# A new order of the stages in all five programs of an eight-core transformer kernel

**Profiler page.** The page is one execution under the profiler, slowest core; times in us unless marked ns, Lnnn a source line. Parts: engine busy times, 40 slices in busy tenths (PEclk is TensorE's granted clock), DMA queues, the critical chain, the costliest instruction groups (busy, mean ns, idle before and its releaser), DMA issues.

```text
span 170.3 us, 5028 instructions; the slowest of 8 cores (168.4 to 170.3 us)
## 1 busy us (share of the span) xinstructions
PE 140.6 (83%) x1970; PEld 103.1 (61%) x1974; DVE 123.9 (73%) x278; ACT 114.4 (67%) x218; POOL 94.9 (56%) x161
## 2 busy tenths in 40 slices
PE   2996679959778979777895978987967999998993
PEld 1353425734534646446674766865955999897982
DVE  6729875889794987999776785769894759875221
ACT  3435799897887677555589778685856567644930
POOL 1943642844885483827754449268355547644640
PEclk9999999999999999999999999999995699999999
DMA  5999999999950000005563000000000000001000
GB/s 105 289 327 305 253 354 267 418 258 330 228 194 2 4 0 4 0 0 141 204 212 131 4 4 0 4 0 6 4 0 0 4 2 4 11 22 35 4 31 31
DMA packets 6807, 17.84 MB, mean 105 GB/s; under 512 B 1832, under 2 KB 3368, under 8 KB 6016
## 3 DMA queue, kind: packets, MB, share of 16 engines
q1 hardware_dynamic: 6784, 17.52, 34.2%
HBM read 16.99 MB, written 0.52 MB: 103 GB/s over the span
## 4 chain that ended last, share of the span: by engine, by line
PE 47%; DVE 25%; issue 10%; ACT 9%; POOL 7%; DVEq 0%; ACTq 0%; POOLq 0%
PE bank L1054 6%; PE bank L1284 5%; PE bank L1456 5%; PE bank L1499 4%; DVE arena L1657 3%; PE bank L1397 3%; POOL arena L212 3%; PE bank L1227 3%; PE bank L1174 2%; PE bank L1098 2%; PE bank L1385 2%; PE bank L1254 2%; ACT arena L867 1%; POOL arena L715 1%; ACT arena L901 1%
## 5 line engine op out<-in xcount | busy, mean ns | idle before, releaser
L212 POOL TENSOR_TENSOR arena<-arena,half 128x1 f32<-128x1 f32 x16 | 12.2, 764 | 26.3 <-DVE arena L201 26.3
L1456 PE MATMUL bank<-arena,w1T 128*128 128x128 f16 x264 | 18.3, 233 | 0.0
L1456 PEld LDWEIGHTS bank<-arena,w1T 128*128 128x128 f16 x264 | 16.9, 105 | 0.6 <-issue 0.6
L229 ACT ACTIVATE arena<-xs,arena 128x256 f32<-128x256 f32 x16 | 9.6, 598 | 10.4 <-POOL arena L214 10.4
L707 POOL TENSOR_TENSOR arena<-arena 128x512 f16<-128x512 f32 (+1 forms) x12 | 12.0, 1019 | 6.1 <-ACT arena L991 6.1
L1499 PE MATMUL bank<-w2T,arena 128*128 128x256 f16 x132 | 15.4, 273 | 0.0
L1657 DVE TENSOR_REDUCE arena<-bank 128x8 f32<-128x512 f32 x16 | 10.7, 685 | 6.5 <-PE bank L1133 6.4
L723 POOL TENSOR_TENSOR arena<-arena 128x512 f16<-128x512 f32 x8 | 10.7, 1334 | 7.0 <-ACT arena L925 6.9
L1284 PE MATMUL bank<-arena,wA 128*128 128x128 f16 x192 | 12.4, 220 | 2.3 <-DVE arena L1776 1.6
L1054 PE MATMUL bank<-wA 128*128 128x512 f16 x36 | 11.7, 474 | 3.0 <-DVE ones_sum L1570 3.0
L979 ACT ACTIVATE arena<-bank,late 128x128 f32<-128x128 f32 x44 | 12.4, 373 | 2.1 <-PE bank L1456 1.5
(11 more groups left out here) (213 smaller groups left out, 384.3 us busy)
## 6 DMA issues: line engine op xcount, KB each, us to landing
arena<-in_w SPq DMA_DIRECT2D x3, 1024.0 KB, 10.8
arena<-in_Wq SPq DMA_DIRECT2D x3, 512.0 KB, 11.0
arena<-in_Wo SPq DMA_DIRECT2D x3, 512.0 KB, 12.0
arena<-in_w1T SPq DMA_DIRECT2D x1, 1408.0 KB, 7.1
arena<-in_w2T SPq DMA_DIRECT2D x1, 1408.0 KB, 7.3
halves<-in_halves SPq DMA_DIRECT2D x1, 1280.0 KB, 15.0
arena<-in_Cq SPq DMA_DIRECT2D x3, 384.0 KB, 12.7
arena<-in_Dq SPq DMA_DIRECT2D x3, 192.0 KB, 12.3
```

What stands on the lines that cost most here:

```text
L212: g.tensor_tensor(ln.rs[:, p, :], ln.ve[:, p, :], half[:, :], ALU.pow).then_inc(ln.rstd, 1)
L229: a.activation(dst, src, ACT.Identity, scale=ln.rs[:, p, :], bias=ln.sh[:, p, :]).then_inc(ln.xn, 1)
L1456: last = pe.matmul(bank[HID4[(p + c) % 2]][:, (j - j0) * P:(j - j0 + 1) * P], w1T[:, wp, k, j * P:(j + 1) * P], xT4[:, p, xp, k, :], start ...
```

**Timings so far.**

| what | value |
| --- | --- |
| time, median of 3 (lowest to highest) | 171.51 us (171.2 to 171.54) |
| the profiled execution: its own time / the span of its slowest core | 172.09 us / 170.3 us |
| busy, share of the span: PE, DVE, ACT, POOL | 83%, 73%, 67%, 56% |
| chain that ended last: PE, DVE, issue, ACT, POOL | 47%, 25%, 10%, 9%, 7% |
| PE busy in 0 to 20 us, 20 to 40, 40 to 60 | 14.13, 16.28, 17.10 us |
| PE busy in 100 to 120 us, 120 to 135, 135 to 150 | 17.08, 12.49, 14.74 us |
| mean share of the 16 DMA engines in 0 to 20, 20 to 40, 40 to 60 us | 0.90, 1.04, 0.48 |

**Reference program.**

```python
x = x + jnp.tanh(g_xattn[0]) * _L0_xattn_ref(_layernorm(x, axis=-1), ctx_512, ctx_512)
x = x + jnp.tanh(g_ffn[0]) * _L0_ffn_ref(_layernorm(x, axis=-1), L0_ffn_gate_w, L0_ffn_gate_b, L0_ffn_val_w, L0_ffn_val_b, L0_ffn_out_w, L0_ffn_out_b)
x = x + jnp.tanh(g_xattn[1]) * _L1_xattn_ref(_layernorm(x, axis=-1), ctx_512, L1_xattn_Wq, L1_xattn_w_kc_q, L1_xattn_w_kc_kv, L1_xattn_W_qr, L1_xattn_W_kr, L1_xattn_Wo)
x = x + jnp.tanh(g_ffn[1]) * _L1_ffn_ref(_layernorm(x, axis=-1), L1_ffn_gate_w, L1_ffn_gate_b, L1_ffn_bias, L1_ffn_w1, L1_ffn_b1, L1_ffn_w2, L1_ffn_b2)
```

**Modification.** Only the numbers in the five lists change; no stage, wait or instruction is added or taken away. Cut to the stages that the prediction speaks of, with the engine named by the functions around them:

```diff
@@ SyncE
-                (rows_in, (0, 1, 4)),
-                (keys_in, (2, 6)),
+                (rows_in, (0, 2, 4)),
+                (keys_in, (1, 6)),
...
@@ GpSimd
-                (rstd(g, ln3), (41, 44, 51, 54)),
+                (rstd(g, ln3), (43, 51, 52, 56)),
...
-                (l_clow(0), (59, 64, 68, 73)),
-                (l_clow(1), (61, 65, 69, 74)),
-                (rstd(g, ln4), (63, 70, 72, 77)),
-                (e_comb, (71, 75, 80, 84)),
+                (l_clow(0), (58, 64, 69, 73)),
+                (l_clow(1), (60, 65, 70, 74)),
+                (rstd(g, ln4), (63, 68, 72, 79)),
+                (e_comb, (71, 75, 81, 84)),
...
@@ ScalarE
-                (normalise(a, ln1, a_qh), (0, 2, 6, 9)),
-                (k_high, (1, 4)),
-                (a_qevac, (3, 7)),
+                (normalise(a, ln1, a_qh), (1, 4, 5, 12)),
+                (k_high, (0, 6)),
+                (a_qevac, (2, 7)),
...
@@ TensorE
-                (keep_warm, (0, 1, 2, 3, 4, 5, 6, 7, 8, 9, 10, 11, 12, 13, 14, 15, 16, 17, 18, 19, 20, 21, 22, 24, 25, 26, 27, 28, 29, 35, 37, 38, 39, 47, 49, 60)),
-                (a_trans, (23, 34, 50, 59)),
-                (a_pass1(0), (30, 41, 53, 73)),
+                (keep_warm, (0, 1, 2, 3, 4, 5, 6, 7, 8, 9, 10, 11, 12, 13, 15, 16, 17, 18, 19, 22, 23, 24, 29, 30, 31, 33, 34, 35, 37, 39, 48, 50, 51, 57, 58, 62)),
+                (a_trans, (14, 27, 43, 63)),
+                (a_pass1(0), (20, 32, 54, 76)),
...
@@ VectorE
-                (variance1, (4, 7, 16, 22)),
-                (a_qhigh, (8, 13, 25, 30)),
+                (variance1, (4, 10, 14, 23)),
+                (a_qhigh, (7, 17, 24, 33)),
                 (a_qnlow, (9,)),
-                (k_low, (10, 24)),
-                (a_keys_high, (11, 23)),
-                (a_max(0), (15, 26, 32, 42)),
+                (k_low, (5, 26)),
+                (a_keys_high, (11, 21)),
+                (a_max(0), (16, 25, 31, 43)),
...
-                (w1_low, (132, 142)),
+                (w1_low, (131, 148)),
...
-                (b2_rows, (184,)),
+                (b2_rows, (149,)),
...
-                (e_route, (170, 180, 190, 196)),
-                (w2_low, (160, 172)),
+                (e_route, (171, 180, 191, 196)),
+                (w2_low, (172, 185)),
```

More of the change, by code:

```diff
@@ L498, in _ @@
                 (context_in, (5,)),
-                (head_query, (10, 15, 19, 22)),
+                (head_query, (10, 15, 20, 22)),
                 (head_out, (11, 16, 21, 23)),
@@ L504, in _ @@
                 (bias_in, (13,)),
-                (rope_swapped, (20,)),
+                (rope_swapped, (19,)),
                 (rope_keys, (18,)),
@@ L751, in _ @@
-                (rstd(g, ln4), (63, 70, 72, 77)),
-                (e_comb, (71, 75, 80, 84)),
-                (e_low(0), (76, 81, 85, 88)),
-                (e_low(1), (78, 82, 86, 89)),
-                (e_low(2), (79, 83, 87, 90)))
+                (zero_corners, (2, 14, 20)),
+                (bias_zero, (0,)),
+                (rstd(g, ln1), (3, 4, 5, 9)),
+                (a_qnlow, (6, 10, 16)),
+                (zero_values, (7,)),
+                (a_values, (8, 12, 15, 23)),
+                (a_keys_late, (11, 17)),
@@ new lines, in _ @@
+                (bias_scale, (19,)),
+                (bias_parts, (21, 26, 27)),
+                (router_weights, (49,)),
+                (rstd(g, ln2), (18, 28, 29, 38)),
+                (f_rparts, (24, 31, 37, 40)),
+                (b2_scale, (22,)),
+                (f_xbias, (25, 34, 41, 47)),
+                (zero_blocks, (1, 13)),
+                (f_round, (36, 39, 45, 50)),
+                (l_keys, (33, 30, 35)),
+                (rstd(g, ln3), (43, 51, 52, 56)),
+                (l_values, (46, 42, 48)),
@@ L757, in _ @@
+                (b2_parts, (32, 44, 54)),
+                (l_plow(0), (53, 57, 61, 66)),
+                (l_plow(1), (55, 59, 62, 67)),
+                (l_clow(0), (58, 64, 69, 73)),
+                (l_clow(1), (60, 65, 70, 74)),
+                (rstd(g, ln4), (63, 68, 72, 79)),
+                (e_comb, (71, 75, 81, 84)),
+                (e_low(0), (76, 80, 85, 88)),
+                (e_low(1), (77, 82, 86, 89)),
+                (e_low(2), (78, 83, 87, 90)))
         @block.scalar
@@ L1028, in _ @@
-                (l_chigh(0), (103, 114, 123, 132)),
-                (l_chigh(1), (107, 116, 124, 134)),
[L1030 to L1037, removed]
@@ L1038, in _ @@
-                (e_high(0), (140, 149, 156, 162)),
-                (e_high(1), (142, 150, 160, 165)),
-                (e_high(2), (144, 152, 161, 166)))
+                (normalise(a, ln1, a_qh), (1, 4, 5, 12)),
+                (k_high, (0, 6)),
+                (a_qevac, (2, 7)),
+                (gates, (3,)),
+                (absolute_sum, (9, 16, 20)),
+                (a_nmax, (8, 14, 23, 38)),
+                (a_exps(0), (10, 18, 26, 41)),
+                (a_exps(1), (11, 19, 28, 42)),
@@ new lines, in _ @@
+                (a_exps(2), (13, 21, 29, 44)),
+                (a_exps(3), (15, 22, 32, 45)),
+                (a_oevac, (17, 25, 36, 51)),
+                (u_out, (24, 37, 55, 69)),
+                (v_out, (27, 39, 57, 71)),
+                (ternary_out, (33, 35, 40)),
+                (wa_high, (31, 43, 60, 73)),
+                (wb_high, (34, 50, 64, 77)),
+                (normalise(a, ln2, f_tr), (30, 47, 52, 62)),
+                (f_xevac, (46, 53, 61, 67)),
+                (f_silu(0), (48, 54, 63, 70)),
@@ new lines, in _ @@
+                (f_silu(1), (49, 56, 66, 75)),
+                (f_hevac, (59, 68, 76, 80)),
+                (l_keys_high, (58, 65)),
+                (normalise(a, ln3, l_tr), (72, 81, 88, 98)),
+                (l_tevac, (74, 83, 91, 101)),
+                (l_qevac(0), (78, 84, 93, 106)),
+                (l_qevac(1), (79, 87, 97, 108)),
+                (l_nmax, (90, 95, 102, 112)),
+                (l_values_high, (82, 85)),
+                (l_exps(0), (92, 99, 109, 117)),
+                (l_exps(1), (94, 105, 110, 118)),
@@ new lines, in _ @@
+                (w1_high, (86, 89)),
+                (l_revac(0), (100, 111, 120, 125)),
+                (l_revac(1), (104, 113, 122, 132)),
+                (l_chigh(0), (103, 114, 123, 133)),
+                (l_chigh(1), (107, 116, 124, 134)),
+                (w2_high, (96, 121)),
+                (normalise(a, ln4, e_tr), (115, 126, 135, 148)),
+                (e_tevac, (119, 128, 138, 151)),
+                (e_tanh, (129, 140, 150, 156)),
+                (e_silu(0), (127, 136, 146, 157)),
@@ L1042, in _ @@
+                (e_silu(1), (130, 139, 147, 162)),
+                (e_ctev, (137, 143, 153, 161)),
+                (e_silu(2), (131, 142, 154, 164)),
+                (e_high(0), (141, 149, 158, 163)),
+                (e_high(1), (144, 152, 159, 165)),
+                (e_high(2), (145, 155, 160, 166)))
         @block.tensor
@@ L1553, in _ @@
-                (e_outp(0), (202, 213, 226, 230)),
-                (e_outp(1), (206, 214, 227, 231)),
-                (e_outp(2), (208, 215, 228, 232)))
+                (keep_warm, (0, 1, 2, 3, 4, 5, 6, 7, 8, 9, 10, 11, 12, 13, 15, 16, 17, 18, 19, 22, 23, 24, 29, 30, 31, 33, 34, 35, 37, 39, 48, 50, 51, 57, 58, 62)),
+                (a_trans, (14, 27, 43, 63)),
+                (a_pass1(0), (20, 32, 54, 76)),
+                (a_pass1(1), (21, 38, 59, 80)),
+                (a_pass1(2), (25, 40, 60, 86)),
@@ new lines, in _ @@
+                (a_pass1(3), (26, 42, 65, 89)),
+                (a_maxT, (28, 46, 70, 91)),
+                (a_scores(0), (36, 52, 74, 94)),
+                (a_scores(1), (41, 53, 77, 95)),
+                (a_scores(2), (44, 64, 78, 97)),
+                (a_scores(3), (45, 66, 81, 99)),
+                (a_weighted(0), (47, 67, 83, 98)),
+                (a_weighted(1), (49, 68, 84, 100)),
+                (a_weighted(2), (55, 72, 85, 105)),
+                (a_weighted(3), (56, 73, 88, 106)),
@@ new lines, in _ @@
+                (scale_sums, (69,)),
+                (u_product, (71, 90, 109, 122)),
+                (v_product, (75, 92, 112, 124)),
+                (a_outT, (61, 82, 93, 107)),
+                (a_product, (79, 96, 114, 126)),
+                (b_product, (87, 102, 118, 130)),
+                (f_trans, (101, 108, 115, 121)),
+                (f_prod(0), (103, 110, 117, 123)),
+                (f_prod(1), (104, 111, 119, 128)),
+                (f_htrans, (113, 120, 129, 135)),
+                (f_outp, (116, 125, 132, 138)),
@@ new lines, in _ @@
+                (l_trans, (127, 137, 144, 156)),
+                (l_query(0), (131, 139, 146, 158)),
+                (l_query(1), (134, 141, 149, 162)),
+                (l_pass1(0), (133, 140, 147, 160)),
+                (l_pass1(1), (136, 142, 152, 165)),
+                (l_maxT, (143, 148, 155, 168)),
+                (l_scores, (145, 151, 163, 171)),
+                (l_sums, (150, 161, 170, 177)),
```

(128 more changed lines are left out.)

**After the run.** Run time went down by 6.6%.

The kernel with the new order took 160.18 us (median of 4, 159.87 to 160.52), the kernel before 171.52 us beside it (171.2 to 171.6). The ratio is 0.934, with a 95% interval of 0.932 to 0.937: 11.3 us, or 6.6%, faster. The forecast was 169.2 us, with a range down to 166.6.

What follows compares the result with a forecast made beforehand. No single engine was taken to bound the kernel; the chain of waits passes through all four compute engines. The sum was 171.5 - 0.8 (start) - 1.5 (VectorE and GpSimd stretch) = 169.2 us, range 166.6 to 172.4 us.

Steps and rivals of the forecast that it cites:

- VectorE and GpSimd stretch each other, worth 1.5 us at the end: Middle and late part: setting apart VectorE and GpSimd instructions that lengthen each other gives back about 1.5 us.
- three forms: A GpSimd subtraction, the power in the norm and a routing comparison: 1.38, 1.19 and 0.79 us of stretch, 3.4 us together.
- other engines end the waits: Middle and late part: reason for expecting only about 1.5 us back at the end, against 3.4 us of stretch.
- the start: TensorE's first transposes begin some 1.8 us sooner, behind 14 fillers instead of 23; 0.8 us counted as gain.
- Instructions of VectorE and GpSimd stretch when both read two inputs: Middle and late part: such instructions take longer side by side, a GpSimd subtraction 2.47 us against 1.09 us alone.
- The first transposes can begin near 9.0 us, 0.8 us of the 1.8 us is kept: Kernel start, TensorE: 14 fillers ahead instead of 23, transposes 1.8 us sooner, much lost in later waits, 0.8 us counted.
- TensorE could stand idle behind a stage with a late input and have its clock granted lower once more: Strongest way to a slower kernel: late input ahead of ready work, lower clock, 173.2 us; chance of slower 0.26.
- The head start: TensorE's first transposes beginning some 1.8 us sooner at the kernel's start, of which 0.8 us was counted.

**Why the prediction was right in direction and wrong in size.**

**The main cause.** The kernel got 11.3 us faster, and about half of that comes from turns: GpSimd and VectorE block each other in fewer places, where one of the two waits until the other's instruction is over. With 28 wide GpSimd subtractions replaced by fills of nearly the same length, which read nothing, the old order came down from 171.5 to 164.8 us and the new one only from 160.2 to 159.5: the turns of these 28 instructions account for 6.8 - 0.7 = 6.1 us, 54% of the gain. Some of this came through the clock. Among cores whose TensorE had a mean grant of 1.00 the four kernels stand at 167.2, 161.8, 157.0 and 156.5 us, so there it is 5.4 - 0.5 = 4.9 of 10.2 us. By place: with the new order only for the stages that begin after 110 us the kernel took 166.1 us, 5.5 us less than before, half of the gain. The other half of the gain, 5.3 us between the two orders with fills, is not the turns of these 28 instructions and is explained only in part (see the end of this section).

**"VectorE and GpSimd stretch each other, worth 1.5 us at the end."** The mechanism was right as far as it went, and its size is the step that failed: it measured about 6 us for 28 of GpSimd's instructions alone (4.9 us at the same granted clock). Two things went wrong in the sizing. First, one instance of each of three forms was added up (1.38 + 1.19 + 0.79 = 3.4 us) and more than half of the sum was given away for "other engines end the waits". The busy times of the two traces show how much there was, on the chain or off it: VectorE 5.0 us and GpSimd 4.6 us less in the same instructions. It also lay elsewhere in part. The two comparisons of the routing took 5.92 us before and 5.97 us after over the four tiles, nothing saved, while GpSimd's sixteen roots went from 12.2 to 10.0 us, its sixteen wide subtractions of the second attention from 20.8 to 17.6 us, and four casts on VectorE, which the prediction did not list, from 3.2 to 1.7 us. Second, the blocked time was taken for work that a neighbour hides. The chain passes through all four engines, and VectorE's share of it fell from 25% to 15%, GpSimd's from 7% to 2%. Six places moved in VectorE's list alone took 4.4 us off the time, although VectorE was busy for only 1.2 us less. That a delay on either engine comes through to the end is a reading of these figures; how much of each comes through was not measured.

**No term for the rest of the order.** Besides the start and the turns the sum held nothing for stages that wait behind others in a new place. The 5.3 us between the orders with fills show that this was not nothing: less the 1.4 us of the start, some 3.9 us are left.

**"Instructions of VectorE and GpSimd stretch when both read two inputs."** That was too narrow in one way and put wrongly in another. They wait for each other's end, they don't run slower: a comparison of 0.22 us that begins beside a GpSimd subtraction ended within 0.1 us behind it. And a VectorE instruction with one wide SBUF input can block too: a GpSimd sum of 8 columns took 1.17 us under a rounding of 128x2048, against 0.196 us in the kernel after, and ended just behind the rounding. A VectorE instruction of 128x512 with one operand in PSUM took its usual 0.68 us at 104.70 us of the kernel before, inside a GpSimd subtraction that ran from 104.36 to 105.44 us.

**"The first transposes can begin near 9.0 us, 0.8 us of the 1.8 us is kept."** They began at 8.58 us instead of 10.79. With the new order in the first 20 us alone the kernel took 170.2 instead of 171.6 us, so 1.4 us are kept (2.6 us on the median core). The term was too small by 0.6 us, a minor part of the miss.

**"TensorE could stand idle behind a stage with a late input and have its clock granted lower once more."** It didn't come in the new order: TensorE was idle for 18.0 us instead of 29.7. A late input did come in another order, where GpSimd's root of a norm was moved behind a stage that waited 3.77 us for a load; that kernel took 165.0 us, with four other moves in it. The clock helped the gain a little. Two cores of the kernel before:

```profile
core 0: 170.3 us, clock 0.980
...
core 2: 168.5 us, clock 0.990
```

and two of the kernel after:

```profile
core 0: 158.2 us, clock 0.989
core 1: 156.7 us, clock 0.999
```

Most cores stood at 0.98 before and at 0.99 or 1.00 after. Cores with a mean grant of 1.00 in both kernels average 167.2 us before and 157.0 us after, 10.2 us apart, so about 1 us of the 11.3 goes with the clock. That is read from cores side by side and was not isolated. The fall in the kernel before lies in the stretch from 120 to 135 us (mean 0.77), behind a stretch from 100 to 120 us in which TensorE was busy for 17.08 of 20 us; the kernel after had its falls on the slowest core earlier, in 38 to 44 us and in 50 to 56 us (mean 0.72 in each).

**What stays open.** The two orders are still 5.3 us apart with the fills. The head start explains about 1.4 us of it; turns of other GpSimd instructions (the norm's root still took up to 1.73 us in the old order with fills) and the plain order of the waits share the rest, and were not separated. The clock is no large part of it, as the cores with a mean grant of 1.00 are 5.3 us apart too.

**What to carry to other kernels.**

Look in the trace for groups whose instances of one shape differ by a factor of two to five between minimum and maximum, on VectorE and GpSimd, and set the timelines of both side by side: where the long ones end just behind the other engine's instruction, they waited for it. In a kernel whose chain often changes engines, count all of such time on both engines as possible gain before anything is taken off, and order the two lists so that short instructions on the chain don't begin under long ones that nobody waits for. To size it, replace the suspect's reads by fills of equal length in both versions: what is left between them is not the turns of these instructions. Compare cores at the same granted clock too. And when places are moved as a test, look in the new trace whether the moved instruction meets what it was meant to meet: here one landed behind a stage that waited for a load, and its run could not be read as a test of the turns.

**What the runs showed that was not expected.**

- GpSimd fills don't block VectorE's two-input instructions here: all four instances of a comparison took 218 ns in a kernel with 84 fills in the place of 28 subtractions, where the median was 1,010 ns. The same section of the Trainium skill ("SBUF — State Buffer", "Who interferes with whom") says that such a VectorE instruction contends with a GpSimd instruction that reads SBUF and not with one that only writes it; by that rule, the trace agrees.
- A fill can itself be blocked. In the new order with five places moved back, on core 3, a GpSimd fill that takes 0.31 us elsewhere took 1.38 us beside a wide VectorE rounding (30.20 to 31.77 us).
- Six moved places in one engine's list were worth 4.4 us (3.6 us at a mean grant of 1.00), although VectorE's busy time fell by only 1.2 us.
- TensorE's busy time didn't change (140.6 and 140.7 us) while the kernel became 6.6% faster.
